# Spreading B two states ahead and splitting a step's sums on TensorE

### What is the reference?

```python
# edges: weighted sums of gathered rows, by target
proj = (x @ gat_w.T).reshape(n, NH, FOUT)
e = leaky_relu(s_src[src] + s_tgt[tgt], 0.2)
exp_e = exp(e - max(e))
denom = segment_sum(exp_e, tgt, n)
agg = segment_sum(proj[src] * (exp_e / denom[tgt])[:, :, None], tgt, n)
# nodes, ordered by degree: 16 states a feature
dA = exp(dt[:, :, None] * A)
dBx = (dt * xc)[:, :, None] * Bm[:, None, :]
def step(h, t):
    dA_t, dBx_t, C_t = t
    h = dA_t * h + dBx_t
    return (h, h @ C_t)
_, y = lax.scan(step, zeros, (dA, dBx, Cm))
# then gates, norms, a feed-forward layer, and the second graph convolution
```

### What was edited?

`spread_b` now takes a state's running number, waits for the chunk's parts itself, and is called in unit n for state n+2, after `spread_c` and `sum_state` of the unit; it waits until the scan of state n has left the bank. The first two states are spread in the unit before the first scan. `sums` is called twice a step: blocks 0 to 3 in the place of "sum", blocks 4 to 7 in the place of the next step's "score", which as a rule has one unit between. The semaphore `summed`, which frees the gathered slot and starts the copy, is raised after the second half.

```diff
@@ -729,16 +729,18 @@
                                                         tscore[:, b % 4, :, c], start=(c == 0), stop=(c == SPLITS - 1))
                     last.then_inc(x_done, 1)
 
-                def sums(s):
-                    pe.wait_ge(weighed, s + 1)
-                    pe.wait_ge(scaled, 2 * (s + 1))
-                    if s >= 1:
-
-                        pe.wait_ge(copied, s)
-                    for k in range(KB):
+                def sums(s, blocks):
+                    if blocks[0] == 0:
+                        pe.wait_ge(weighed, s + 1)
+                        pe.wait_ge(scaled, 2 * (s + 1))
+                        if s >= 1:
+
+                            pe.wait_ge(copied, s)
+                    for k in blocks:
                         lane = psA[0:W, 0:ROW + 1] if k % 2 == 0 else psA[LANE:BOTH, 0:ROW + 1]
                         last = nc.tensor.matmul(lane, sel[:, s % 4, k], rows[:, s % SLOTS, k], start=(k < 2), stop=(k >= KB - 2))
-                    last.then_inc(summed, 1)
+                    if blocks[-1] == KB - 1:
+                        last.then_inc(summed, 1)
 
                 def count(step):
                     pe.wait_ge(oh_ready, step + 1)
@@ -767,10 +769,14 @@
                                                 start=False, stop=True, skip_group_check=True)
                     last.then_inc(strip_summed, 1)
 
-                def spread_b(c, n, slot):
-
-                    if c * DSTATE + n >= 2:
-                        pe.wait_ge(scanned, c * DSTATE + n - 1)
+                def spread_b(at):
+                    c, n = divmod(at, DSTATE)
+                    slot = c % 2
+                    if n == 0:
+                        pe.wait_ge(parts_ready, c + 1)
+                    if at >= 2:
+
+                        pe.wait_ge(scanned, at - 1)
                     nc.tensor.matmul(drive[n % 2], pick[:, n:n + 1].to_broadcast([128, 128]),
                                      parts[:, slot].unsqueeze(1).to_broadcast([128, 2, CH]), start=True, stop=True).then_inc(b_done, 1)
 
@@ -793,11 +799,11 @@
                     if n == 0 and on(LEAVE):
                         sum_state(e, DSTATE - 1)
                     if on(SCAN):
-                        if n + 1 < DSTATE:
-                            spread_b(c, n + 1, u)
                         spread_c(c, n, u)
                         if n:
                             sum_state(c, n - 1)
+                        if c * DSTATE + n + 2 < NCH * DSTATE:
+                            spread_b(c * DSTATE + n + 2)
                     if n == 0 and on(PROJECT):
                         if a == 0:
                             pe.wait_ge(params_in, 16 * 12)
@@ -864,18 +870,22 @@
                             last = nc.tensor.matmul(proj[:, m], in_w[:, k, (2 + m) * 128:(3 + m) * 128], xT[:, 1 - u, k], start=(k == 0), stop=(k == 1))
                         if m == 1:
                             last.then_inc(z_done, 1)
-                    if n == DSTATE - 1 and on(GATES):
-                        pe.wait_ge(parts_ready, b + 1)
-                        spread_b(b, 0, 1 - u)
+                    if n == DSTATE - 1 and on(GATES) and b == 0:
+                        spread_b(0)
+                        spread_b(1)
 
                 def body():
                     for what, j, n in order():
                         if what == "prepare":
                             exchange(-1)
+                        elif what == "score" and j >= 1:
+                            sums(j - 1, range(HALF, KB))
                         elif what == "weigh":
+                            if j == NSB:
+                                sums(NSB - 1, range(HALF, KB))
                             exchange(j)
                         elif what == "sum" and j < NSB:
-                            sums(j)
+                            sums(j, range(HALF))
                         elif what == "count":
                             count(j)
                         elif what == "degrees":
```

### What did one profiled run look like?

How to read it: one execution, slowest core, us unless ns; L and a number is a source line. 1 busy time by engine, 2 the same in 40 slices (tenths; PEclk the granted TensorE clock), 3 DMA queues, 4 the chain that set the end, 5 groups by cost and what they waited for, 6 DMA issues and landing times. The chain is left out here.

```text
span 5812.1 us, 62070 instructions
## 1 busy us (share of the span) xinstructions
PE 3361.7 (58%) x18569; PEld 2099.4 (36%) x18569; DVE 3065.2 (53%) x6448; ACT 1731.8 (30%) x5389; POOL 3364.0 (58%) x3365
## 2 busy tenths in 40 slices
PE   4895846777777778777355554434433334333343
PEld 3774634444444444443244443222222222222222
DVE  2776844999989989898588884000000000000015
ACT  1443434666656656665122221000000000000012
POOL 1675777666656666666111102777777777777730
PEclk7665567888878888888688886666666666666676
DMA  4334454333333333334111111333333333333332
GB/s 135 94 96 118 130 140 124 99 101 104 103 92 101 103 99 104 100 99 106 45 36 36 36 35 58 104 102 103 102 103 102 103 102 103 103 103 102 103 91 71
DMA packets 296935, 551.43 MB, mean 95 GB/s; under 512 B 110762, under 2 KB 170264, under 8 KB 296141
## 3 DMA queue, kind: packets, MB, share of 16 engines
q0 software_dynamic: 163328, 427.37, 26.8%
q1 hardware_dynamic: 133288, 120.32, 7.6%
HBM read 508.33 MB, written 38.98 MB: 94 GB/s over the span
## 5 line engine op out<-in xcount | busy, mean ns | idle before, releaser
L646 POOL DMA_INDIRECT loc_rows<-proj_rows,loc_src x1568 | 1570.2, 1001 | 897.9 <-issue 557.0
L1353 POOL DMA_INDIRECT gcn_rows<-x_scaled_rows,gcn_src x1568 | 1526.5, 974 | 605.7 <-issue 605.4
L1389 PE MATMUL gcn_psA<-gcn_rows,gcn_sel 128*48 128x256 f32 x3136 | 681.5, 614 | 1236.3 <-issue 1197.1
L1440 DVE TENSOR_TENSOR sums<-sums,gcn_psT 128x96 f32 x196 | 50.0, 255 | 1846.8 <-PE gcn_psT L1376 1846.8
L1389 PEld LDWEIGHTS gcn_psA<-gcn_rows,gcn_sel 128*48 128x48 f32 x3136 | 333.0, 195 | 1477.6 <-issue 1477.6
L1407 ACT COPY gcn_part<-gcn_psA 112x256 f32<-112x256 f32 x196 | 72.9, 372 | 1959.5 <-PE gcn_psA L1389 1959.5
L740 PE MATMUL loc_psA<-loc_rows,loc_sel 128*48 128x261 f32 x3136 | 534.4, 498 | 128.9 <-ACT loc_part L930 125.7
L1215 DVE TENSOR_TENSOR_SCAN loc_h<-loc_decay,loc_state,loc_psB 128x250 f32<-128x250 f32 x800 | 542.4, 720 | 15.2 <-ACT loc_decay L954 7.6
L911 ACT ACTIVATE loc_rows<-loc_rows 128x64 f32<-128x64 f32 x1960 | 499.9, 334 | 0.5
L788 PE MATMUL loc_psY<-loc_hc,ident 128*128 128x500 f32 x800 | 478.6, 684 | 13.4 <-DVE loc_hc L1251 13.4
L740 PEld LDWEIGHTS loc_psA<-loc_rows,loc_sel 128*48 128x48 f32 x3136 | 248.9, 156 | 385.9 <-issue 263.3
(11 more groups left out here) (260 smaller groups left out, 5875.1 us busy)
## 6 DMA issues: line engine op xcount, KB each, us to landing
loc_dstrow<-dst_sel_d SPq DMA_DIRECT2D x392, 96.0 KB
loc_rows<-proj_rows,loc_src POOLq DMA_INDIRECT x1568
gcn_rows<-x_scaled_rows,gcn_src POOLq DMA_INDIRECT x1568
proj_rows<-tab_rows SPq DMA_DIRECT2D x10, 634.8 KB
loc_tscore<-target_scores SPq DMA_DIRECT2D x392, 2.2 KB
tab_xt<-xT_d SPq DMA_DIRECT2D x10, 625.0 KB
loc_xrows<-x_d SPq DMA_DIRECT2D x10, 625.0 KB
loc_xr<-ordered_rows SPq DMA_DIRECT2D x25, 250.0 KB
```

Of the source, the lines that this page charges most:

```text
L646: pool.indirect_dma_start(rows[:, s % SLOTS, k, 0:ROW], None, S.proj, bass.IndirectOffsetOnAxis(ap=src[:, s * KB + k:s * KB + k + 1], axis ...
L1353: pool.indirect_dma_start(rows[:, s % SLOTS, k, :], None, S.x1d, bass.IndirectOffsetOnAxis(ap=src[:, s * KB + k:s * KB + k + 1], axis=0)). ...
L1389: last = nc.tensor.matmul(lane, sel[:, s % 4, k], rows[:, s % SLOTS, k], start=(k < 2), stop=(k >= KB - 2))
```

### How fast was the old version?

| what | value |
|---|---|
| median of 3 runs | 5809.53 us (5809.47 to 5816.17) |
| profiled execution | 5813.86 us, span 5812.1 us |
| scans of the state units | from 986.6 to 2738.3 us of the span, 800 in 400 units |
| VectorE busy, 960 to 1400 us | 384.50 of 440 us |
| VectorE busy, 1850 to 2300 us | 412.29 of 450 us |
| TensorE busy, 1850 to 2300 us | 357.42 of 450 us, granted clock 0.87 |
| GpSimd busy, 1850 to 2300 us | 298.50 of 450 us |

### What was predicted before the run?

VectorE was taken to set the pace in the changed part, with one large hole, the wait for B. 5809.5 - 101.3 + 15 (C) + 10 (gates) + some 5 (B left) = 5738 us, range 5706 to 5782.

### Faster or slower?

Run time stayed within half a per cent, down by 0.2%.

The changed kernel takes 5800.81 us (median of 12 runs, 5792.37 to 5805.71), the kernel before in the same session 5811.32 us (5806.36 to 5818.78). The ratio is 0.998, 95% interval 0.9971 to 0.9989: a small gain, clear of noise, and a seventh of the one that was forecast. The profiled execution has a span of 5799.4 us.

The account below looks back on a forecast made before the run.

Parts of the forecast that it names:

- What bounds the stage: Scan stage: VectorE sets the pace, 2.8 us of a unit's 4.4 us in scans and products; edge work fills most of the rest.
- The wait for B goes: VectorE before the multiplication of B: almost all of 101.3 us in 61 waits for the B spread was to go.
- 15 us allowed for new waits on C: Product with C: projections and edge work start up to 1.4 us later, TensorE has slack; 15 us of new waits.
- TensorE's 284.4 us of waiting for the product with C: TensorE slack, 284.4 us, taken as room for projections and edge work to start up to 1.4 us later.
- The 10 us for the gates' first remainder: Gates' first remainder: already waits 13.1 us, and its matmul comes later too; another 10 us added.
- the 5 us of waiting for B that were to be left: Multiplication of B: some 5 us of the 101.3 us wait was expected to remain.
- Gathers later, counted as nothing: Gathers start later as sums end a unit later; GpSimd idles 541.2 us, a gather has two steps to land; counted nothing.
- The case that the prediction made against itself: TensorE held at the scan in 400 units spreads C too late: 160 us cost, about 5868 us; chance of slower 0.05.

### Why was the prediction wrong?

The prediction was 5738 us (range 5706 to 5782), 71 us below the time before; the change brought 10.5 us, to 5800.81 us.

- **What bounds the stage: right.** The prediction had VectorE set the pace of the scan, with one large hole, the 101.3 us of waiting for the spread of B. Kernels with less idle time on VectorE in this stage were faster by about as much: with the halved sums alone the stage fell by 52.1 us (1753.2 to 1701.1) and the kernel by 54.7 us.
- **The wait for B goes: right.** Almost all of it was expected to go; it fell from 101.3 us to nothing.
- **The step that failed: 15 us allowed for new waits on C.** The prediction took the spread of C to stay on time but for these 15 us. The new waits were 71.6 us (3.2 to 74.8 us of idle before the product with C), and this is the main cause of the small gain. The new wait for the scan of state n stands on TensorE ahead of the unit's projections and edge work, and the one-bank spread of C for the next state stands behind them. The prediction saw that these start later, but set against it TensorE's 284.4 us of waiting for the product with C. That slack lay behind the projections, just ahead of the C spread; the change used it up by waiting in front of them instead (240.4 us for the scan). And slack summed over 400 units says nothing about the crowded ones: the convolution (3.54 us) and half a step of sums (1.09 us) alone need 4.63 us between a scan's end and the spread of C, and 25.2 us of the waits stood right behind that unit.
- **That it is this order, and not TensorE's load, was shown** by moving the spread of B, with its wait, behind the projections and changing nothing else: the idle before C fell to 23.7 us, B stayed early, and the kernel took 5746.11 us, 67 us below the kernel before in that session. With B spread ahead and the sums in one piece the idle before C was 126.4 us and the time 5816.04 us, no gain; with the halves alone it was 5758.63 us. So the halved sums brought the gain, 54.7 us, and the spread of B ahead, as placed, gave most of it back. TensorE's clock is no rival: in the mean of the stage 0.86 of full speed was granted, before and after.
- **Two allowances that were not needed.** The 10 us for the gates' first remainder, thought to come later too, did not appear (13.1 us of waiting before, 13.2 after), nor did the 5 us of waiting for B that were to be left.
- **Not foreseen: VectorE's instructions got longer by 19.4 us** in the stage (1599.33 to 1618.73 us busy), mostly the leaky ReLU of the scores, 202 to 336 ns in the mean; the long ones stand beside GpSimd's products (last section). So the account of the stage: 101.5 us less idle before B, 71.6 us more before C, 0.6 us less elsewhere, 19.4 us longer instructions, together 11.1 us less.
- **Gathers later, counted as nothing: right for waiting.** The sums end a unit later, and so the gathers start later. GpSimd waited longer for the sums (228.9 to 311.2 us), yet VectorE waited no more for gathered rows than 7.8 us before and 7.4 us after, from 960 to 2700 us. But 304.7 of the 541.2 us of GpSimd's idle time, which the prediction took as room, were put down to issue, and those stayed as they were (304.7 us), which suggests that they were no room to wait in.
- **The case that the prediction made against itself named the right mechanism,** C too late because TensorE is held at the scan, at a price of 0.4 us a unit; it was 71.6 us over 400 units, 0.18 us. A risk seen that clearly should have been worked out for the crowded units, not put in as a remote case.

### What carries over to other kernels?

TensorE's matmuls ran here in the order of the program, so a wait put in early was paid by everything behind it: before moving an operation ahead, look at what its wait will now stand in front of, and whether something there has a deadline. Spread it early, but behind the work that is already free to run. Judge slack at the most crowded unit, not by its sum, and level the load between units first: here half of the wait went by moving four blocks of sums into a slot that had no TensorE work.

### What did the runs show of the hardware?

A VectorE instruction of 0.19 us took up to 2.37 us when it met two elementwise products on GpSimd. VectorE and GpSimd in the changed kernel, from 1129.5 us (start us, duration):

```profile
1130.78 0.18 DVE L1128 TENSOR_TENSOR loc_score<-loc_rows,loc_psX 128x32 f32<-128x32 f32 x1
1130.99 2.36 DVE L1129 SCALAR_TENSOR_TENSOR loc_leaky<-loc_score 128x32 f32<-128x32 f32 x1
1133.39 0.19 DVE L1130 TENSOR_TENSOR loc_expo<-loc_leaky,loc_psX 128x32 f32<-128x32 f32 x1
```

```profile
1130.86 1.25 POOL L679 TENSOR_TENSOR loc_zs<-loc_tz,loc_z 128x500 f32<-128x500 f32 x1
1132.06 1.24 POOL L665 TENSOR_TENSOR loc_xc<-loc_tanh,loc_conv 128x500 f32<-128x500 f32 x1
1133.45 0.98 POOL L646 DMA_INDIRECT loc_rows<-proj_rows,loc_src  x1 [0.16 <-issue]
```

The leaky ReLU, both of whose inputs are in SBUF, started 0.13 us into GpSimd's first product and ended at 1133.35 us, when the second had ended (1133.30 us). The Trainium skill, on the page "SBUF — State Buffer", section "SBUF: two separate sides", says that VectorE and GpSimd share a pair of SBUF ports as an exclusive lock, which a VectorE instruction with two SBUF inputs takes against a GpSimd instruction that reads SBUF, and that the other one blocks until it is free. This trace agrees, 2.36 us against 0.19. It is no single case. In the changed kernel 17 of the 132 leaky ReLUs from 980 to 2750 us were long, and they are all that overlapped a GpSimd product; each ended 0.05 to 0.07 us after one did. VectorE's instruction before it, whose second input is in PSUM, overlapped such products 18 times there and never took more than 0.19 us:

```profile
L1128 DVE TENSOR_TENSOR loc_score<-loc_rows,loc_psX x132: 173/182/189, 991.5 to 2740.0; 128x32 f32<-128x32 f32 x132
L1129 DVE SCALAR_TENSOR_TENSOR loc_leaky<-loc_score x132: 191/192/2366, 991.7 to 2740.2; 128x32 f32<-128x32 f32 x132
```

(The three times are shortest, median and longest, in ns.) Where two GpSimd products stood back to back, VectorE waited for both in five cases of seven and went on after the first in two. One thing stays open: with B behind the projections five leaky ReLUs began, by the trace, 0.12 to 0.16 us before the product and still lasted to its end (1.43 to 1.47 us); GpSimd's times are rough, so who came first there is not settled.

How often the two meet goes with the halved sums: the mean of the leaky ReLU was 202 ns before and 196 with B ahead alone, with one long one each, against 336 in the changed kernel, 260 with the halves alone and 331 with B behind the projections, with 15 to 20 long ones beside a product each. By which shift in time the halves bring them together was not isolated. Other instructions gained: VectorE's product with the gate (`loc_y` by `loc_zs`, both in SBUF) went from 1197 ns in the mean to 966 in the changed kernel and 708 with the halves alone.
